# An adding DMA for the last residual: h2 written to the output first, the down stage's result added in HBM

## The chip, the cores and the metric

The kernel runs on one core of one Trainium2 chip. The metric is the device time of one execution in microseconds (us), and the median of the runs is taken. The engines are TensorE (PE in the profile, with its weight loads as PEld), VectorE (DVE), ScalarE (ACT), GpSimd (POOL) and SyncE (SP), which here only issues DMAs.

## What is computed

16 images of 64 channels x 256 positions x 4 heads, and 16 texts of 77 tokens x 256. Three layers follow each other. The first is a token mixer over the image. Its output gets the text appended, 333 tokens of 256 features a batch. The second is a gated linear attention with its own feed-forward part. The third is a feed-forward layer with fake quantization, and the change lies at its end:

```python
h = tok(x)
h = concatenate([h, txt], axis=1)
h = h + attn(layernorm(h))
h = h + ffn(layernorm(h))

def ffn(x):
    xq = act_fake_quant(x, clip_x[0])
    gate = einsum('bsh,ih->bsi', xq, weight_fake_quant(w_gate))
    up = einsum('bsh,ih->bsi', xq, weight_fake_quant(w_up))
    h = act_fake_quant(silu(gate) * up, clip_down[0])
    return einsum('bsi,hi->bsh', h, weight_fake_quant(w_down))
```

act_fake_quant scales by the largest absolute value over all batches. So the third layer can't begin before the second has ended for all 16 batches, and its down projection can't begin before gate and up have ended for all.

## The kernel before

The program has four stages, split by these two global maxima. Waits on semaphores are all written out by hand.

**Passes (0 to about 845 us).** A pipeline over the 16 batches (layers, lines 367 to 388), two batches' buffers in turn (SLOTS). Each engine walks its own fixed order of steps. A batch's result after two layers, with residual, goes into the SBUF tile h2[128, 16, 3, 256], which holds all batches (add, lines 1245 to 1250; it counts up h2_ready, which starts at 2). SP loads two batches ahead (lines 472 to 481): it waits for h0_done and xh_ready of batch j, then loads image and text of batch j + 2.

**Gate and up (about 845 to 952 us).** Eight pairs of batches. GpSimd normalizes and rounds batches 2 to 15 from h2 into zi (lines 1425 to 1436), TensorE transposes and multiplies, and the gated product stays in the SBUF tile hidden.

**Down (about 953 us to the end).** Eight pairs again. For pair i:
- ScalarE scales and rounds the pair's hidden values (round_hidden, lines 999 to 1006), writing hq.
- VectorE clips them (clip_hidden, lines 1335 to 1342, L1338 and L1342) and counts up hq_ready. It does this for pair i + 1 before it turns to pair i's results.
- TensorE multiplies with the down weights: for each batch three groups of 6 matmuls into two PSUM banks (down, lines 799 to 809). It waits for hq_ready and, since banks are reused after two pairs, for ot_ready of pair i - 2. dn_done counts the batches.
- VectorE multiplies each batch's sums by the scale and writes them from PSUM to otmp[b] (rescale, lines 1344 to 1352, L1350 and L1352); b is 0 or 1, the batch's place in its pair. It waits for dn_done of the batch and for of_ready, that is, until GpSimd has added the batch two before it, which had the same otmp[b].
- GpSimd adds otmp[b] and h2 into outbuf[b] (lines 1437 to 1444, L1442 and L1443: 256 image rows, then 77 text rows). It waits for ot_ready and for out_done[b], that is, until the output DMA of the batch two before has landed.
- SP waits for of_ready and issues two DMAs a batch from outbuf[b] to the output in HBM (lines 482 to 489, L487 and L489: 256 KB and 77 KB, in rows of 1 KB). Line 491 waits for the last ones.

SP has one queue in program order: constants, weights, the loop of loads, the loop of outputs. GpSimd's program is likewise: steps of the passes, rounding, adds. The loops of the down stage on VectorE, TensorE and ScalarE go through pair_loop (lines 390 to 396), which loops over the first six pairs by two and writes the last two out.

Of the kernel before, what the change touches and what calls it, by code (L numbers as in the profile page):

```python
# [7 lines left out]
ALU = mybir.AluOpType  # L8
# [3 lines left out]
P = 128  # L12
B = 16
C = 64
L = 256
H = 4
TXT = 77
T = L + TXT
# [16 lines left out]
PAIRS = B // 2  # L35
# [4 lines left out]
SLOTS = (0, 1)  # L40
# [25 lines left out]
def fusion_layer(nc, A, out):  # L66
    ctx = ExitStack()
    with ctx:  # L68
# [3 lines left out]
        def sem(name):  # L72
            return ctx.enter_context(nc.semaphore(name))
# [24 lines left out]
        poolz = sb("poolz", [P, 8])  # L98
# [20 lines left out]
        h2 = sb("h2", [P, B, TILES, D])  # L119
# [103 lines left out]
        outbuf = [later(TILES, D) for _ in SLOTS]  # L223
        otmp = [later(TILES, D) for _ in SLOTS]
# [96 lines left out]
        h2_ready = sem("h2_ready")  # L321
# [31 lines left out]
        hb_ready = sem("hb_ready")  # L353
        dn_done = sem("dn_done")
        ot_ready = sem("ot_ready")
        of_ready = sem("of_ready")
        amax_ready = sem("amax_ready")
        across_ready = sem("across_ready")
        x_ready = [sem(f"x_ready{s}") for s in SLOTS]
# [30 lines left out]
        def pair_loop(eng, pair):  # L390

            with eng.Fori(0, PAIRS // 2 - 1) as i:
                for par in SLOTS:
                    pair(i * 2 + par, par, True)
            for par in SLOTS:
                pair(PAIRS - 2 + par, par, par == 0)
# [24 lines left out]
        @block.sync  # L421
        def _(sp):
            def const(dst, src):
                sp.dma_start(dst, src).then_inc(const_ready, 16)

            def late(dst, src, slow=False):
                sp.dma_start(dst, src, allow_slow_non_contiguous=slow).then_inc(late_ready, 16)

            sp.dma_start(xs[0][0:C, :], A["x"][0:C, :]).then_inc(x_ready[0], 16)
            sp.dma_start(x2s[0], A["x2"][0:P, :].rearrange("p (m l) -> p m l", m=KC)).then_inc(x_ready[0], 16)  # L430
            const(w_kv, A["w_kv"])
            const(w_q, A["w_q"])
            const(bq[:, 0:1], A["bq"])
            const(raw_m.rearrange("p (a b) -> p a b", a=2), A["w_biasT"].rearrange("(a p) b -> p a b", p=P))
            const(raw_mask, A["maskT"].rearrange("(a p) b -> p a b", p=P))
            const(raw_k1, A["Wgk1T"])
            const(clips[:], A["clips"])
            const(ident[:], A["ident"])
            const(headblk[:], A["headblk"])
            const(cols[:], A["cols"])  # L440
            def weight_(dst, n):
                sp.dma_start(dst, A[n].rearrange("(k p) n -> p k n", p=P)).then_inc(w_ready, 16)

            def ffn(dst, src):
                sp.dma_start(dst, src).then_inc(ffn_ready, 16)

            late(causal[:], A["causal"])
            for c in range(8):
                late(Wgk2[16 * c:16 * c + 16, :], A["Wgk2"][:, (c // 4) * P:(c // 4 + 1) * P])
            late(obc, A["w_res"].rearrange("a h c -> a (h c)")[C:C + 1, :].rearrange("a (m p) -> p (a m)", p=P), slow=True)  # L450
            late(out_w, A["out_w"].rearrange("(k p) n -> p k n", p=P))
            late(ln_g, A["ln_g"].partition_broadcast(P))
            late(ln_b, A["ln_b"].partition_broadcast(P))
            late(b2row, A["b2"].partition_broadcast(P))
            sp.wait_ge(prep_pool, 2)
            sp.dma_start(slots[0].h1[0:TXT, 2, :], A["txt"][0:TXT, :]).then_inc(txt_ready[0], 16)
            sp.dma_start(xs[1][0:C, :], A["x"][C:2 * C, :]).then_inc(x_ready[1], 16)
            sp.dma_start(x2s[1], A["x2"][P:2 * P, :].rearrange("p (m l) -> p m l", m=KC)).then_inc(x_ready[1], 16)
            for dst, n in ((Wv, "Wv"), (Wq, "Wq"), (Wk, "Wk"), (Wg, "Wg")):
                weight_(dst, n)  # L460
            ffn(raw_g[:, 0:FC, :], A["w_gate"][0:FC * P, :].rearrange("(a p) b -> p a b", p=P))
            ffn(raw_g[0:FH, FC, :], A["w_gate"][FC * P:FF, :])
            ffn(raw_g[FH:P, FC, :], A["w_gate"][FC * P:FF, :])
            ffn(raw_u[:, 0:FC, :], A["w_up"][0:FC * P, :].rearrange("(a p) b -> p a b", p=P))
            ffn(raw_u[0:FH, FC, :], A["w_up"][FC * P:FF, :])
            ffn(raw_u[FH:P, FC, :], A["w_up"][FC * P:FF, :])
            ffn(raw_d, A["w_down"].rearrange("(a p) b -> p a b", p=P))
            for dst, n in ((Wo, "Wo"), (W1, "W1"), (W2, "W2")):
                weight_(dst, n)
            sp.dma_start(b1c[:], A["b1"]).then_inc(w_ready, 16)  # L470
            sp.dma_start(slots[1].h1[0:TXT, 2, :], A["txt"][TXT:2 * TXT, :]).then_inc(txt_ready[1], 16)
            with sp.Fori(0, PAIRS - 1) as i:
                for s in SLOTS:
                    j = i * 2 + s
                    sp.wait_ge(h0_done, j + 1)
                    sp.dma_start(xs[s][0:C, :], A["x"][bass.ds((j + 2) * C, C), :]).then_inc(x_ready[s], 16)
                    sp.dma_start(x2s[s], A["x2"][bass.ds((j + 2) * P, P), :]
                                 .rearrange("p (m l) -> p m l", m=KC)).then_inc(x_ready[s], 16)
                    sp.wait_ge(xh_ready, j + 1)
                    sp.dma_start(slots[s].h1[0:TXT, 2, :],  # L480
                                 A["txt"][bass.ds((j + 2) * TXT, TXT), :]).then_inc(txt_ready[s], 16)
            with sp.Fori(0, PAIRS) as i:
                for b in SLOTS:
                    j = i * 2 + b
                    sp.wait_ge(of_ready, j + 3)
                    ob = outbuf[b]
                    sp.dma_start(out[bass.ds(j * T, L), :].rearrange("(t p) f -> p t f", p=P),  # L487
                                 ob[:, 0:2, :]).then_inc(out_done[b], 16)
                    sp.dma_start(out[bass.ds(j * T + L, TXT), :], ob[0:TXT, 2, :]).then_inc(out_done[b], 16)  # L489
            for b in SLOTS:  # L490
                sp.wait_ge(out_done[b], 32 * PAIRS + 32)


        @block.tensor
# [517 lines left out]
        def _(dve):  # L1012
# [331 lines left out]
            def rescale(i, par, b):  # L1344
                j = i * 2 + b
                dve.wait_ge(dn_done, j + 5)
                dve.wait_ge(of_ready, j + 1)
                dve.wait_ge(sh_ready, 1)
                bank = PS[4 * par + 2 * b:4 * par + 2 * b + 2]
                tt(otmp[b][:, 0:2, :], bank[0][:].rearrange("p (a b) -> p a b", a=2),  # L1350
                   sdrow[:].unsqueeze(1).to_broadcast([P, 2, D]), ALU.mult)
                tt(otmp[b][0:TXT, 2, :], bank[1][0:TXT, 0:D], sdrow[0:TXT, :], ALU.mult).then_inc(ot_ready, 1)  # L1352
# [6 lines left out]
                for b in SLOTS:  # L1359
                    rescale(i, par, b)  # L1360

            pair_loop(dve, down)


        @block.gpsimd
        def _(pool):
# [1 line left out]
            g.memset(poolc[:], -0.5).then_inc(prep_pool, 1)  # L1368


            for n, start in enumerate((zr_ready, zt_done, xq_ready, of_ready)):
                g.memset(poolz[:, n:n + 1], 0.0).then_inc(start, 2)
            for n, start in enumerate((ot_ready, dn_done)):
                g.memset(poolz[:, 4 + n:5 + n], 0.0).then_inc(start, 4)
            for b, start in enumerate(out_done):
                g.memset(poolz[:, 6 + b:7 + b], 0.0).then_inc(start, 32)

            for w in slots:
                g.memset(w.h1[:, 2, :], 0.0)
# [45 lines left out]
            for j in range(2, B):  # L1425
                b = j % 2
                pool.wait_ge(zr_ready, j + 1)
                for t in range(TILES):
                    n = j * TILES + t
                    last = g.tensor_scalar(zy[b][:, t, :], h2[:, j, t, :], za[:, n:n + 1], zb[:, n:n + 1], ALU.mult, ALU.add)  # L1430
                last.then_inc(zyp_ready, 1)
                pool.wait_ge(zyp_ready, j - 1)
                pool.wait_ge(zt_done, j + 1)
                g.tensor_scalar(zi[b], zy[b], MAGIC, MAGIC, ALU.add, ALU.subtract).then_inc(zr_ready, 1)
                pool.wait_ge(zr_ready, j + 3)
                g.tensor_scalar(zi[b], zi[b], QMAX, -QMAX - 1.0, ALU.min, ALU.max).then_inc(zi_ready, 1)
            with pool.Fori(0, PAIRS) as i:  # L1437
                for b in SLOTS:
                    j = i * 2 + b
                    pool.wait_ge(ot_ready, j + 5)  # L1440
                    pool.wait_ge(out_done[b], i * 32 + 32)  # L1441
                    g.tensor_tensor(outbuf[b][:, 0:2, :], otmp[b][:, 0:2, :], h2[:, j, 0:2, :], ALU.add)  # L1442
                    g.tensor_tensor(outbuf[b][0:TXT, 2, :], otmp[b][0:TXT, 2, :], h2[0:TXT, j, 2, :],  # L1443
                                    ALU.add).then_inc(of_ready, 1)


# [49 lines left out]
```

## Time and profile before

| what | value |
|---|---|
| median of 3 runs | 1021.37 us (1019.77 to 1024.0) |
| the profiled execution | 1023.03 us |
| its span, first to last instruction | 1021.2 us |
| mean granted TensorE clock | 0.946 |
| TensorE busy | 899.6 us (88%) |
| VectorE busy | 686.1 us (67%) |
| ScalarE busy | 453.4 us (44%) |
| GpSimd busy | 291.1 us (29%) |
| HBM read, written | 16.20 MB, 5.46 MB |

The span is the profiled execution alone, and the 1.8 us between it and that execution's time lie around it. Busy shares are means over four stages with different limits. The profile divides the span into 40 slices of 25.5 us, each with a digit for the busy tenths. The rows below come from the views that follow single instructions: a timeline names start, duration, engine, line and operands, and in brackets how long the engine had been idle and what released it. "wts" stands for the outbuf, otmp and hq buffers, which lie in the weights' room in the last two stages; "arena" for hidden, "bank" for PSUM. Issues of DMAs stand on the queue SPq, and their duration is that of the issue, not of the transfer.

### The profile page before, as it was taken

What the parts mean: (1) busy time and instruction counts of PE and PEld (TensorE: products, weight loads), DVE (VectorE), ACT (ScalarE), POOL (GpSimd) and SP (SyncE); (2) the same over time, 40 slices, a digit from 0 to 9 for tenths busy, and PEclk for the clock granted to TensorE, in tenths of its full rate; (3) what the DMA queues carried; (4) which work ended last, traced back from release to release, by engine and by line L of the source; (5) the groups of instructions that cost most, each with busy time, mean ns of one, the idle gap of its engine ahead of it and who ended that gap; (6) DMA issues with size and microseconds to landing.
All of it is one profiled execution on the core that took longest, in us unless ns stands there. A gap on an engine that the chain in (4) does not pass through costs nothing. (4 is left out here: it accounts for less than half of the span.)

```text
span 1021.2 us, 14544 instructions
## 1 busy us (share of the span) xinstructions
PE 899.6 (88%) x4846; PEld 637.2 (62%) x4846; DVE 686.1 (67%) x1674; ACT 453.4 (44%) x838; POOL 291.1 (29%) x281
## 2 busy tenths in 40 slices
PE   4789999999999999999999999999989674777494
PEld 3566767677777777676767677777756352334252
DVE  3777677766767676767677766767645325888584
ACT  1234453535444444444353545444433124556690
POOL 2212222212131313212222212131302015994087
PEclk9799999999999999999999999999969676999698
DMA  6500000000000000000000000010000000000023
GB/s 173 152 1 19 6 24 1 25 2 24 0 24 0 24 0 24 0 24 24 0 24 0 24 0 24 0 24 0 3 1 1 1 0 1 0 0 1 12 94 110
DMA packets 18140, 22.04 MB, mean 22 GB/s; under 512 B 2765, under 2 KB 14526, under 8 KB 18110
## 3 DMA queue, kind: packets, MB, share of 16 engines
q1 hardware_dynamic: 18110, 21.66, 7.5%
q8 instruction: 16, 0.26, 0.1%
q14 instruction: 14, 0.11, 0.0%
HBM read 16.20 MB, written 5.46 MB: 21 GB/s over the span
## 5 line engine op out<-in xcount | busy, mean ns | idle before, releaser
L1391 POOL TENSOR_TENSOR arena<-arena,poolc 128x3 f32<-128x3 f32 (+1 forms) x48 | 38.8, 808 | 496.9 <-DVE arena L1098 496.9
L733 PE MATMUL bank<-wts,arena 128*128 128x256 f32 (+1 forms) x576 | 129.5, 379 | 0.7 <-ACT arena L947 0.7
L617 PE MATMUL bank<-arena,wts 128*128 128x333 f32 x384 | 120.0, 448 | 1.5 <-DVE arena L1164 0.8
L722 PE MATMUL bank<-arena,wts 128*128 128x333 f32 x384 | 115.4, 457 | 2.3 <-ACT arena L940 1.2
L733 PEld LDWEIGHTS bank<-wts,arena 128*128 128x128 f32 (+1 forms) x576 | 100.1, 176 | 24.0 <-issue 1.2
L644 PE MATMUL bank<-wts,arena 128*128 128x256 f32 x384 | 96.0, 394 | 8.2 <-DVE arena L1217 8.2
L722 PEld LDWEIGHTS bank<-arena,wts 128*128 128x128 f32 x384 | 73.6, 195 | 44.2 <-ACT arena L940 10.5
L644 PEld LDWEIGHTS bank<-wts,arena 128*128 128x128 f32 x384 | 72.1, 194 | 33.6 <-DVE arena L1217 14.8
L617 PEld LDWEIGHTS bank<-arena,wts 128*128 128x128 f32 x384 | 71.5, 190 | 30.7 <-DVE arena L1164 1.3
L1249 DVE TENSOR_TENSOR h<-bank,arena 128x256 f32 (+3 forms) x48 | 17.3, 416 | 94.7 <-PE bank L733 94.7
L947 ACT ACTIVATE arena<-bank,b1c 128x333 f32<-128x333 f32 x96 | 51.2, 534 | 41.7 <-PE bank L722 41.7
L572 PE MATMUL bank<-wts,arena 128*128 128x256 f32 x256 | 65.0, 400 | 1.7 <-ACT arena L845 1.7
L784 PE MATMUL bank<-wts,wgT 128*128 128x333 bf16 (+1 forms) x192 | 43.6, 333 | 23.4 <-DVE arena L1315 22.4
L990 ACT ACTIVATE wts<-bank,c 128x333 f32<-128x333 f32 x88 | 46.8, 541 | 38.7 <-PE bank L784 37.0
L865 ACT ACTIVATE arena<-bank,cols 128x333 f32<-128x333 f32 x32 | 18.4, 626 | 99.2 <-PE bank L603 99.2
L1315 DVE SCALAR_TENSOR_TENSOR arena<-bank,c,wts 128x333 f32 (+1 forms) x88 | 47.0, 560 | 18.7 <-ACT wts L990 17.6
L1242 DVE SCALAR_TENSOR_TENSOR arena<-arena 128x666 f32<-128x666 f32 x48 | 40.6, 846 | 26.6 <-ACT arena L947 26.6
L572 PEld LDWEIGHTS bank<-wts,arena 128*128 128x128 f32 x256 | 49.9, 199 | 10.9 <-ACT arena L845 2.3
L1116 DVE RECIPROCAL arena<-arena 128x512 f32<-128x512 f32 x16 | 53.4, 3340 | 0.0
L1223 DVE SCALAR_TENSOR_TENSOR arena<-arena,bank 128x256 f32<-128x256 f32 x48 | 20.2, 476 | 49.3 <-PE bank L644 49.3
L1403 POOL TENSOR_TENSOR arena<-arena,poolc 128x6 f32<-128x6 f32 x16 | 21.2, 1325 | 109.5 <-DVE arena L1096 109.5
L954 ACT ACTIVATE arena<-arena 128x666 f32<-128x666 f32 x48 | 36.1, 753 | 35.9 <-DVE arena L1242 35.9
(183 smaller groups left out, 1811.8 us busy)
## 6 DMA issues: line engine op xcount, KB each, us to landing
arena<-in_x SPq DMA_DIRECT2D x32, 256.0 KB, 3.4
out<-wts SPq DMA_DIRECT2D x16, 256.0 KB
wts<-in_W SPq DMA_DIRECT2D x2, 768.0 KB, 9.4
arena<-in_txt SPq DMA_DIRECT2D x16, 77.0 KB
out<-wts SPq DMA_DIRECT2D x16, 77.0 KB
arena<-in_w_down SPq DMA_DIRECT2D x1, 704.0 KB, 8.0
arena<-in_w_gate SPq DMA_DIRECT2D x1, 640.0 KB, 7.4
arena<-in_w_up SPq DMA_DIRECT2D x1, 640.0 KB, 6.8
```

Source lines behind the costliest of these rows:

```text
L572: last = mm(bank[:, c * L:(c + 1) * L], src[:, st, c * P:(c + 1) * P], ew[:, st, :], start=(st == 0), stop=(st == 1))
L617: last = mm(bk[b][:, 0:T], W[:, k, m * P:(m + 1) * P], w.xn[:, k, 0:T], start=(k == 0), stop=(k == KC - 1))
L644: last = mm(bk[b][:, (t % 2) * D:(t % 2 + 1) * D], a[:, k, t * P:(t + 1) * P], W[:, k, :], start=(k == 0), stop=(k == KC - 1))
L722: last = mm(bk[(m + 2) % 3][:, 0:T], W1[:, k, m * P:(m + 1) * P], w.xn2[:, k, 0:T], start=(k == 0), stop=(k == KC - 1))
L733: last = mm(bk[2 - t][0:n, 0:D], w.hid[:, k, t0:t0 + n], W2[:, k, :], start=(k == 0), stop=(k == MC - 1), skip_group_check=True)
L784: last = mm(bank[rows, 0:T], w_[:, k, a * P:min(FF, (a + 1) * P)], xq[par][b][:, k, 0:T], start=(k == 0), stop=(k == KC - 1))
L947: a_(w.hid[:, m, :], bk[(m + 2) % 3][:, 0:T], ACT.Identity, bias=b1c[:, m:m + 1]).then_inc(hl_ready, 1)
L990: a_(sg[u % 3], PS[2 * (u % 3)][:, 0:T], ACT.Silu, scale=c12[:, 0, a:a + 1]).then_inc(silu_ready, 1)
L1116: v.reciprocal(tq, tq).then_inc(tqr_ready, 1)
L1242: stt(hh, hh, 0.01, hh, ALU.mult, ALU.max).then_inc(lk_ready, 1)
L1315: stt(hidden[:, i, u, :], PS[2 * (u % 3) + 1][:, 0:T], c12[:, 1, a:a + 1], sg[u % 3], ALU.mult, ALU.mult).then_inc(hidn_ready, 1)
L1391: g.tensor_tensor(w.rs[:, 0, 0:n], w.pw[:, 0, 0:n], poolc[:, 0:n], ALU.pow).then_inc(sem_r, 1)
```

## The change

The residual h2 goes to the output by plain DMAs from SP. They stand behind the loop of loads, and each waits for h2_ready of its batch. GpSimd waits for all of them (base_done) before its loop over the down stage's results. That loop no longer adds. It issues two DMAs a batch from otmp[b] to the output with accumulation, so that the DMA adds what it brings to what HBM holds. VectorE's rescale waits for out_done[b], the landing of the adding DMAs two batches before, in place of of_ready. outbuf is then used only as zy, in the stage before. VectorE's loop over the pairs is written out, eight pairs. Three small memsets that gave semaphores their start values go.

```diff
-            with sp.Fori(0, PAIRS) as i:
-                for b in SLOTS:
-                    j = i * 2 + b
-                    sp.wait_ge(of_ready, j + 3)
-                    ob = outbuf[b]
-                    sp.dma_start(out[bass.ds(j * T, L), :].rearrange("(t p) f -> p t f", p=P),
-                                 ob[:, 0:2, :]).then_inc(out_done[b], 16)
-                    sp.dma_start(out[bass.ds(j * T + L, TXT), :], ob[0:TXT, 2, :]).then_inc(out_done[b], 16)
+            with sp.Fori(0, B) as j:
+                sp.wait_ge(h2_ready, j + 3)
+                sp.dma_start(out[bass.ds(j * T, L), :].rearrange("(t p) f -> p t f", p=P),
+                             h2[:, j, 0:2, :]).then_inc(base_done, 16)
+                sp.dma_start(out[bass.ds(j * T + L, TXT), :], h2[0:TXT, j, 2, :]).then_inc(base_done, 16)
+            sp.wait_ge(base_done, 32 * B)
             for b in SLOTS:
-                sp.wait_ge(out_done[b], 32 * PAIRS + 32)
+                sp.wait_ge(out_done[b], 32 * PAIRS)
...
                 dve.wait_ge(dn_done, j + 5)
-                dve.wait_ge(of_ready, j + 1)
+                if i:
+                    dve.wait_ge(out_done[b], i * 32)
                 dve.wait_ge(sh_ready, 1)
...
-            pair_loop(dve, down)
+            for i in range(PAIRS):
+                down(i, i % 2, i < PAIRS - 1)
...
-            for n, start in enumerate((zr_ready, zt_done, xq_ready, of_ready)):
+            for n, start in enumerate((zr_ready, zt_done, xq_ready)):
...
-            for b, start in enumerate(out_done):
-                g.memset(poolz[:, 6 + b:7 + b], 0.0).then_inc(start, 32)
...
+            pool.wait_ge(base_done, 32 * B)
             with pool.Fori(0, PAIRS) as i:
                 for b in SLOTS:
                     j = i * 2 + b
                     pool.wait_ge(ot_ready, j + 5)
-                    pool.wait_ge(out_done[b], i * 32 + 32)
-                    g.tensor_tensor(outbuf[b][:, 0:2, :], otmp[b][:, 0:2, :], h2[:, j, 0:2, :], ALU.add)
-                    g.tensor_tensor(outbuf[b][0:TXT, 2, :], otmp[b][0:TXT, 2, :], h2[0:TXT, j, 2, :],
-                                    ALU.add).then_inc(of_ready, 1)
+                    g.dma_start(out[bass.ds(j * T, L), :].rearrange("(t p) f -> p t f", p=P), otmp[b][:, 0:2, :],
+                                accum_op=ALU.add).then_inc(out_done[b], 16)
+                    g.dma_start(out[bass.ds(j * T + L, TXT), :], otmp[b][0:TXT, 2, :],
+                                accum_op=ALU.add).then_inc(out_done[b], 16)
```

## Rows read from the trace of the kernel before

**Rows 1.** The page: busy time by engine; POOL and clock in 40 slices.

```profile
PE 899.6 (88%) x4846; PEld 637.2 (62%) x4846; DVE 686.1 (67%) x1674; ACT 453.4 (44%) x838; POOL 291.1 (29%) x281
...
POOL 2212222212131313212222212131302015994087
PEclk9799999999999999999999999999969676999698
```

**Rows 2.** Busy time by stretch: from:to, length, then the engines by name.

```profile
core 0: us, PE busy (x) PEld busy (x) DVE busy (x) ACT busy (x) POOL busy (x), PEclk, DMA share, GB/s
...
988.00:1008.00 20.00, 16.01 (x111) 9.55 (x109) 15.54 (x19) 9.01 (x8) 17.54 (x12) 1.00 0.30 102
1008.00:1021.20 13.20, 2.29 (x16) 1.21 (x14) 2.37 (x6) 0.00 (x0) 7.75 (x8) 0.67 0.38 130
```

**Rows 3.** Timeline of POOL: start us, duration, line, operands, idle before.

```profile
1001.38 2.47 POOL L1442 TENSOR_TENSOR wts<-wts,h 128x512 f32<-128x512 f32 x1 [0.87 <-DMA out<-wts]
1003.81 1.51 POOL L1443 TENSOR_TENSOR wts<-wts,h 77x256 f32<-77x256 f32 x1
...
1008.07 1.27 POOL L1442 TENSOR_TENSOR wts<-wts,h 128x512 f32<-128x512 f32 x1 [0.84 <-DMA out<-wts]
1009.30 0.73 POOL L1443 TENSOR_TENSOR wts<-wts,h 77x256 f32<-77x256 f32 x1
```

**Rows 4.** Timeline of SP: issues of batch 10, the last issue.

```profile
1005.52 0.38 SPq L487 DMA_DIRECT2D out<-wts  x1
1006.20 0.32 SPq L489 DMA_DIRECT2D out<-wts  x1
...
1018.92 0.32 SPq L489 DMA_DIRECT2D out<-wts  x1
```

**Rows 5.** Timeline of DVE, batch 2 and from 1001 us on.

```profile
973.14 0.67 DVE L1350 TENSOR_TENSOR wts<-bank,sdrow 128x512 f32<-128x512 f32 x1
...
1001.54 1.19 DVE L1338 TENSOR_SCALAR wts<-arena 128x1998 bf16<-128x1998 f32 x1
1002.83 2.07 DVE L1342 TENSOR_SCALAR wts<-wts 128x3663 bf16<-128x3663 bf16 x1
1005.40 0.69 DVE L1350 TENSOR_TENSOR wts<-bank,sdrow 128x512 f32<-128x512 f32 x1 [0.50 <-POOL wts L1443]
1006.01 0.41 DVE L1352 TENSOR_TENSOR wts<-bank,sdrow 77x256 f32<-77x256 f32 x1
```

**Rows 6.** Timeline of PE: the first group of a batch pair; the last group.

```profile
968.64 0.72 PE L806 MATMUL bank<-wdT,wts 128*128 128x256 bf16 x5
...
973.90 0.72 PE L806 MATMUL bank<-wdT,wts 128*128 128x256 bf16 x5
...
1004.96 0.72 PE L806 MATMUL bank<-wdT,wts 128*128 128x256 bf16 x5 [1.40 <-DVE wts L1342]
...
1009.99 0.30 PE L808 MATMUL bank<-wdT,wts 64*77 64x256 bf16 x1
```

**Rows 7.** Min/median/max ns of one instruction, by line.

```profile
L1442 POOL TENSOR_TENSOR wts<-wts,h x16: 1261/1270/2907, 966.0 to 1016.2; 128x512 f32<-128x512 f32 x16
...
L1443 POOL TENSOR_TENSOR wts<-wts,h x16: 717/728/1683, 967.3 to 1017.4; 77x256 f32<-77x256 f32 x16
...
L1342 DVE TENSOR_SCALAR wts<-wts x8: 1205/2078/2772, 958.5 to 1002.8; 128x3663 bf16<-128x3663 bf16 x8
```

**Rows 8.** The queue's wait for the last outputs, the loads' landing.

```profile
SPq L491 <- DMA out<-wts: 1.4, 1, 1.4
...
arena<-in_x SPq DMA_DIRECT2D x32, 256.0 KB, 3.4
```

**Rows 9.** Last load issued by SP; first stretch's DMA rate; POOL's first add.

```profile
720.11 0.32 SPq L480 DMA_DIRECT2D arena<-in_txt  x1
...
0.00:25.50 25.50, 11.55 (x42) 9.51 (x42) 7.71 (x14) 4.82 (x12) 5.45 (x19) 1.00 0.67 173
...
966.04 1.27 POOL L1442 TENSOR_TENSOR wts<-wts,h 128x512 f32<-128x512 f32 x1 [35.02 <-DVE wts L1352]
```

More of the change, by code:

```diff
@@ L355, in fusion_layer @@
         ot_ready = sem("ot_ready")
-        of_ready = sem("of_ready")
+        base_done = sem("base_done")
         amax_ready = sem("amax_ready")
```

## The prediction, made before the change was built or run

> **What bounds the kernel now.** I begin with the page [rows 1]. TensorE is busy for 88% of the span, but GpSimd's (POOL's) last three digits of 40 are 0, 8 and 7: it sleeps, and then works almost through to the end. What changes is the down stage, from 960 us on, so the share of the whole span says little. The table by stretch [rows 2] shows that stage: in 20 us GpSimd works 17.54, VectorE 15.54 and TensorE 16.01, and from 1008 us on almost only GpSimd and the DMA queues work.
>
> The timelines show what ends last. GpSimd's adds for batch 10 begin at 1001.38 and end at 1005.32; those for batch 12, in the same buffer, begin at 1008.07, and the profile says that they waited for the output's DMA [rows 3]. SP issues batch 10's two DMAs from 1005.52 to 1006.52 [rows 4]. So a loop through one output buffer sets the pace: adds 3.94 us, 0.20 to SP, issues 1.00, landing 1.55, sum 6.69 us per pair of batches. VectorE's rescale waits in its turn for GpSimd (0.50 idle before 1005.40) [rows 5], and its clip of the next pair is late for TensorE, which waits 1.40 at 1004.96 [rows 6]. Left alone, TensorE does a pair in 973.90 - 968.64 = 5.26 us [rows 6]. So each steady pair loses 1.4 us, and TensorE ends at 1010.29, with 10.9 us behind it. Both could be won.
>
> The sum is made against the profiled execution: 1021.2 us of span in 1023.0, so 1.8 outside. That is 1.7 above the median of the three runs (1021.4); I apply the difference to the median. A measurement of this kernel can tell about 0.5% from no change, 5.1 us.
>
> **The residual's write.** It adds 32 plain DMAs, 5.46 MB, on SP. They stand behind the loop of loads, whose last issue is at 720.11 [rows 9]; so for most batches they go out in one burst. At the 173 GB/s of the first stretch [rows 9] all of it takes 32 us. In SP's queue nothing that others need stands behind them, and GpSimd, which waits for base_done, works on the rounding until 931 us and then idles 35.02 us [rows 9]. Cost 0, covered by the 211 us from 720 to 931. If the cover were gone, the burst's 32 us would be the bound, and the first adding DMA would be late.
>
> **GpSimd's adds leave.** 32 instructions go: alone 1.27 and 0.73 us a batch, beside VectorE's clip 2.47 and 1.51 [rows 3, 7]. In the clip's longer instruction the other side of that meeting falls from a median of 2.08 to at best 1.21 [rows 7]. TensorE gains this only if the new loop is shorter than its 5.26 us. The buffers outbuf drop out of the stage and with them their wait. SP's 32 issues move to GpSimd, and with them the work of issuing. Three memsets at the start, the loop that VectorE's down stage loses, and the exchanged counter cost nothing: the start waits for loads, and the stage waits for longer things. They reach neither end of the range.
>
> **The new loop.** rescale of batch j + 2 now waits until both adding DMAs of batch j have landed. Behind it on VectorE stand the other rescale and the next pair's clip, and TensorE and, through the matmuls' count, ScalarE wait for that. TensorE's own wait for ot_ready reaches two pairs back and hides. The loop is:
> - rescale, 1005.40 to 1006.42: 1.02 [rows 5].
> - To GpSimd: 0.20, as from GpSimd to SP [rows 3, 4].
> - Issuing two DMAs. No row shows GpSimd issuing one. From below: SP's 0.38 and 0.32 with 0.30 between, 1.00 [rows 4]. From above: the adds' contended 3.98 [rows 3]. I take the uncontended adds of the same tiles, being the same engine, and SP's gap: 1.27 + 0.73 + 0.30 = 2.3.
> - Slowed by the clip. The clip, two VectorE instructions, falls right behind the rescales, so on the first batch's issue in each pair. The adds lose 3.98 - 2.00 = 2.0 there [rows 3]. They read SBUF and an issue does not, so 0 is the lower bound; blocked for the clip's whole 1.19 + 1.21 [rows 5, 7], 2.4 is the upper. I take 1.0.
> - Landing after the last issue. A plain write takes 1.4 to 1.55 [rows 3, 4, 8], the lower bound. An adding DMA must also read HBM; the loads take 3.4 [rows 8]. One after the other would be 4.9, the upper bound. Read and write overlap piece by piece, so I take a load without its issue, 3.0.
> - Back to VectorE: 0.1 [rows 3, 5].
>
> Sum 7.6 us per pair against 6.7 today. Batch 2's rescale starts at 973.14 [rows 5] and needs batch 0's DMAs, long landed by then. Batch 14's starts six loops later, 973.14 + 6 x 7.6 = 1018.7. Add 1.22 to GpSimd, 2.3 for batch 14's issues, 2.3 for batch 15's, 3.0 of landing, and 0.56 from the last landing to the span's end (1019.24 + 1.4 to 1021.2) [rows 4, 8]: 1028.1. That is +6.9, so **1028.3 us** on the median. Each us of landing is worth 7, each of issue 8.
>
> First the row on contention: two engines meet, and the add takes 2.47 in place of 1.27 [rows 3]. The Trainium skill (SBUF — State Buffer, Who interferes with whom, the box on the "DVE blocks DMA" trap) says more: while VectorE runs in a two-port mode, GpSimd can't write the descriptors of a DMA at all. That speaks against this change, and by it the stall would be the upper bound; what it gives is the third rival.
>
> The Trainium skill (DMA: Bandwidth & Descriptors, Anatomy of one DMA — SWDGE (gpsimd) path) fits such a DMA as about 2.0 us plus bytes over 436 GB/s. An estimate from that page is 2.2 us for the text's DMA, and with it as landing the sum would be 5.6 us lower, 1022.7. No row here has such a DMA.
>
> **Rivals.**
> 1. *Faster: TensorE's pace is the bound.* Issuing is as cheap as on SP and landing near a plain write. It decides where the loop falls under 5.26 us, that is issue, stall and landing together under 3.9, 2.4 less than I take. TensorE would then end at 968.64 + 7 x 5.26 = 1005.5, with the one 0.5 us wait of the first pairs 1006.0; then 0.1 + 1.22 + 3.9 + 0.56 gives 1011.8, so 1012.0 us on the median. For it: the lower bounds give issue 1.0 and landing 1.5, ending at 1010.5 us. Against it: GpSimd takes longer than others over the same tile, and HBM is read too. It stays faster by 0.5% as long as the loop is under 5.8.
> 2. *An even exchange.* No stall, the rest as I take it: loop 6.6, end 973.14 + 39.6 + 1.22 + 4.6 + 3.0 + 0.56 = 1022.1, so 1022.3 us. The wait has only changed its name. For it: an issue doesn't read the tiles.
> 3. *GpSimd is shut out for the whole clip.* Stall 2.4, loop 9.0, end at 1036.5, so 1036.7 us. For it: the doubled adds [rows 3]. Against: the meeting costs 1.2 there on one add, not a whole clip. With landing at 4.9 as well it is 1050.
> 4. *The change's write doesn't lie where it says.* Not spread over the batches but in a burst from 720 us on; if it held up the passes, up to its 32 us, the time would be up to 1053. Against: no load is due after 720.11 [rows 9].
>
> **Numbers.** Forecast 0.36, rival 1 0.28, rival 2 0.22, rival 3 0.11, rival 4 0.03. Rival 2's case spans -0.5% to +0.5% (loops of 5.8 to 7.4); mine, 3 and 4 lie above it: faster 0.28, same 0.22, slower 0.50. The likeliest case's own range is 1026 to 1035. The whole range goes from near the lower bounds, 1012, to 1046, short of both landing and stall at their upper bounds.
>
> **What would show it.** In the changed profile: no add on GpSimd in the down stage; rescales of one buffer 7.6 us apart, waiting for an output DMA; GpSimd's issues at 1.3 and 0.7 us, the first one longer beside the clip; the clip's second half at 1.2 us; the last matmul later than 1010.3; all residual DMAs after 720 us, with the passes unchanged. I am wrong if the rescales come 5.3 us apart and TensorE waits for nothing (rival 1), if landing dominates past 4 us, or if the stage before 960 us gets longer.

## The result, and the profile after the change

| | before | after |
|---|---|---|
| median, us | 1021.17 | 1029.86 |
| lowest to highest, us | 1019.77 to 1024.0 | 1028.6 to 1032.71 |
| ratio after to before | | 1.0087, 95% interval 1.0068 to 1.0106 |
| span of the profiled execution, us | 1021.2 | 1028.4 |
| last matmul of the down stage ends, us | 1010.3 | 1014.9 |

The change makes the kernel 0.9% slower. The forecast was 1028.3 us and 0.50 for slower. The median before is of four runs here; the 1021.37 of the table above is that of the first three.

**Where the time went.** First the stretches up to the down stage, after and then before (columns as in [rows 2]):

```profile
720.00:745.00 25.00, 21.70 (x106) 15.96 (x104) 17.49 (x61) 9.60 (x19) 5.58 (x6) 0.94 0.57 193
745.00:845.00 100.00, 77.14 (x318) 52.17 (x318) 40.56 (x112) 29.74 (x54) 10.85 (x10) 0.77 0.02 8
...
988.00:1008.00 20.00, 17.25 (x91) 9.39 (x90) 11.39 (x16) 8.39 (x7) 12.74 (x12) 0.76 0.83 99
```

```profile
720.00:745.00 25.00, 22.00 (x108) 16.05 (x106) 17.49 (x59) 9.60 (x19) 5.75 (x5) 0.96 0.02 4
745.00:845.00 100.00, 77.48 (x318) 52.39 (x318) 40.35 (x112) 29.74 (x54) 11.20 (x10) 0.77 0.00 0
```

From 720 to 745 us the DMA engines carry 193 GB/s, before it was 4, and in both stretches TensorE and VectorE work as before, to a per cent or two. The residual's writes begin behind the last load at 719.53, 28 of the 32 go out within 24 us, and the two of batch 14 and of batch 15 follow when their h2 is ready, batch 15's at 842:

```profile
719.53 0.32 SPq L480 DMA_DIRECT2D arena<-in_txt  x1
720.41 0.42 SPq L484 DMA_DIRECT2D out<-h  x1
...
842.53 0.32 SPq L486 DMA_DIRECT2D out<-h  x1
```

So the loss lies in the down stage. Its start wanders by some us from run to run, whatever the kernel (first matmul between 957.2 and 960.9 in all profiles of this study). So I measure the stage from its first matmul to the end of the span: 61.3 us before (959.89 to 1021.2), 69.4 after (959.01 to 1028.4). VectorE's timeline in it, beside [rows 5]:

```profile
971.18 0.68 DVE L1349 TENSOR_TENSOR wts<-bank,sdrow 128x512 f32<-128x512 f32 x1
...
997.91 0.69 DVE L1349 TENSOR_TENSOR wts<-bank,sdrow 128x512 f32<-128x512 f32 x1 [3.00 <-issue]
...
998.85 1.19 DVE L1336 TENSOR_SCALAR wts<-arena 128x1998 bf16<-128x1998 f32 x1
1000.14 1.36 DVE L1340 TENSOR_SCALAR wts<-wts 128x3663 bf16<-128x3663 bf16 x1
1001.42 0.67 DVE L1349 TENSOR_TENSOR wts<-bank,sdrow 128x512 f32<-128x512 f32 x1
...
1005.32 0.69 DVE L1349 TENSOR_TENSOR wts<-bank,sdrow 128x512 f32<-128x512 f32 x1 [2.90 <-issue]
...
1016.00 0.69 DVE L1349 TENSOR_TENSOR wts<-bank,sdrow 128x512 f32<-128x512 f32 x1 [2.10 <-issue]
...
1019.80 0.69 DVE L1349 TENSOR_TENSOR wts<-bank,sdrow 128x512 f32<-128x512 f32 x1 [2.78 <-issue]
```

L1349 is the rescale, L1336 and L1340 are the clip. Batch 2 starts at 971.18 and batch 14 at 1016.00, so a pair takes 44.82 / 6 = 7.47 us. Before, the steady pairs took 6.69 [rows 3], but not all pairs did. The same six loops ended with batch 14's rescale at 1010.12, in the kernel before:

```profile
1010.12 0.69 DVE L1350 TENSOR_TENSOR wts<-bank,sdrow 128x512 f32<-128x512 f32 x1 [1.78 <-issue]
```

From 973.14 [rows 5] that is 36.98 us, or 6.16 a pair. So 7.8 of the stage's 8.1 us are in these six loops. What stands before them is 1.1 us shorter than before, and what stands behind them 1.3 us longer (12.4 against 11.1). The rescales at 997.91 and 1005.32, of the odd batches, stood still for 3.00 and 2.90 us. The profile names no releaser for them (issue); that it is the landing of the DMAs two batches before is shown below by a1 and a4, which take only this wait away. The rescale at 1001.42, of an even batch, came right behind the clip: its own buffer was free in time. So in the steady pairs only the loop through the odd batches' buffer sets the pace.

TensorE's granted clock is lower in this stretch, 0.76 where it was 1.00 [rows 2]. Its timeline has a group of five matmuls at 1.25 us, the 1.2 GHz level, after a wait of 2.12 us for the clip; at the 2.4 GHz level it took 0.72 [rows 6].

```profile
1001.56 1.25 PE L804 MATMUL bank<-wdT,wts 128*128 128x256 bf16 x5 [2.12 <-DVE wts L1340]
...
1009.36 0.30 PE L806 MATMUL bank<-wdT,wts 64*77 64x256 bf16 x1
```

This costs nothing here. Batch 13's matmuls end at 1009.66, and its rescale begins 3.2 us later, at 1012.88.

GpSimd's timeline has the other half of the loop, beside [rows 3]:

```profile
995.59 1.25 POOL L1440 DMA_DIRECT2D out<-wts  x1 [0.75 <-DVE wts L1351]
996.34 1.43 POOL L1442 DMA_DIRECT2D out<-wts  x1
999.69 1.75 POOL L1440 DMA_DIRECT2D out<-wts  x1 [1.93 <-DVE wts L1351]
1000.44 1.93 POOL L1442 DMA_DIRECT2D out<-wts  x1
...
1021.58 1.25 POOL L1440 DMA_DIRECT2D out<-wts  x1 [1.70 <-DVE wts L1351]
1022.33 1.43 POOL L1442 DMA_DIRECT2D out<-wts  x1
```

The adds are gone. A batch takes two issues, whose rows overlap: 1.25 for the image's and 1.43 for the text's, 2.18 from the first start to the last end (995.59 to 997.77). The queues of the page, beside [rows 8]:

```profile
q1 hardware_dynamic: 18110, 21.66, 7.4%
q0 software_dynamic: 5888, 5.46, 4.6%
...
out<-wts POOLq DMA_DIRECT2D x16, 256.0 KB, 4.6
```

The software queue is GpSimd's. It moves a quarter of the bytes of SP's hardware queue (5.46 of 21.66 MB) and holds the DMA engines more than half as long (4.6% against 7.4%). From the start of an issue to its landing it takes 4.6 us.

### The profile page after: what moved, and what is told of

It is laid out like the page before. It is cut to its first block, busy times and chain, and to the rows that moved or that the text cites. A ratio compares the mean times of both kernels' runs of the same rounds, so it can differ in the third digit from the quotient of the medians.

```text
span 1028.4 us, 14535 instructions
## 1 busy us (share of the span) xinstructions
PE 902.6 (88%) x4846; PEld 638.1 (62%) x4846; DVE 680.2 (66%) x1674; ACT 453.3 (44%) x838; POOL 286.3 (28%) x278
## 3 DMA queue, kind: packets, MB, share of 16 engines
q1 hardware_dynamic: 18110, 21.66, 7.4%
q0 software_dynamic: 5888, 5.46, 4.6%
## 4 chain that ended last, share of the span: by engine, by line
PE 42%; issue 31%; DVE 14%; POOL 5%; ACT 3%; SPq 2%; DMA 2%; DVEq 0%; POOLq 0%; ACTq 0%
PE bank L731 12%; PE bank L720 11%; PE bank L615 5%; PE bank L782 4%; PE bank L556 2%; POOL arena L1401 2%; DVE arena L1084 2%; POOL arena L1389 2%; DVE arena L1259 1%; PE bank L804 1%; PE bank L601 1%; DVE arena L1313 1%; DVE arena L1232 1%; PE bank L660 1%; ACT arena L938 1%
## 5 line engine op out<-in xcount | busy, mean ns | idle before, releaser
L804 PE MATMUL bank<-wdT,wts 128*128 128x256 bf16 (+1 forms) x240 | 41.3, 311 | 13.7 <-DVE wts L1340 13.7
```

The costliest lines, as they stand in the source:

```text
L804: mm(o, hq[par][:, b * FC + a, t0:t0 + n], wdT[:, a, :], start=(a == 0), stop=False)
```

## The experiments

Each kernel was timed in rounds against the kernel before on its chip; the ratios are to that. "Stage" is again first matmul to end of span.

| kernel | median us | ratio, 95% interval | stage us |
|---|---|---|---|
| changed kernel | 1029.86 | 1.0087 (1.0068 to 1.0106) | 69.4 |
| a1, a buffer for every batch | 1015.44 | 0.9948 (0.9927 to 0.9968) | 54.3 |
| a4, four buffers | 1015.8 | 0.9940 (0.9919 to 0.9960) | 54.6 |
| a2, GpSimd's DMAs don't add (residual missing from the output) | 1014.7 | 0.9935 (0.9915 to 0.9955) | 52.8 |
| a3, SP's DMAs, no adding (residual missing) | 1011.82 | 0.9914 (0.9895 to 0.9932) | 50.0 |
| b1, kernel before, a buffer for every batch | 1017.78 | 0.9974 (0.9960 to 0.9987) | 59.0 |
| b2, kernel before, plus the residual's writes | 1021.07 | 0.9997 (0.9984 to 1.0011) | 59.4 |
| b3, kernel before, VectorE's loop written out | 1021.32 | 0.9998 (0.9984 to 1.0012) | 61.8 |
| c1, adding DMAs and adds mixed | 1021.09 | 1.0004 (0.9991 to 1.0017) | 60.8 |
| c2, four buffers, last batch by add and plain write | 1012.88 | 0.9912 (0.9884 to 0.9939) | 52.8 |

**a1: is it the wait for the buffer?** My theory was the loop rescale, issues, landing, rescale through one otmp. The rival was the adding DMAs' throughput.

```diff
+        freed = arena[:].rearrange("p (r n) -> p r n", r=PAIRS)
+        def room(i, b):
+            return freed[:, i, b * TILES * D:(b + 1) * TILES * D].rearrange("p (t f) -> p t f", t=TILES)
...
-                if i:
-                    dve.wait_ge(out_done[b], i * 32)
...
-                tt(otmp[b][:, 0:2, :], bank[0]
+                tt(room(i, b)[:, 0:2, :], bank[0]
```

> The changed kernel, with a buffer of its own for every batch's rescaled sums (in the freed places of hidden), so that rescale waits for no landing; the adding DMAs stay. Theory, the wait for landing in a loop through one buffer sets the pace of 7.4 us a pair: the pace falls to TensorE's 5.26 us, VectorE's 3 us idles before every other rescale go, span about 1014 us against 1028.4. Rival, the adding DMAs' own throughput: in the down stage the DMA engines are 0.77 to 0.83 busy at 88 to 99 GB/s, so 682 KB a pair takes some 5.7 us and the landings fall behind the issues: rescales at 5.3 us, last landing late, span about 1018. Second rival, GpSimd's issues are the bound: they take 4.9 us of 7.4, so no change to 1028 only if they grow when crowded.

Measured: span 1013.7, where the theory said 1014. The table by stretch, what VectorE waited for in the down stage (us, times, longest), and the timelines of GpSimd's issues and VectorE's clip:

```profile
988.00:1008.00 20.00, 16.96 (x116) 10.20 (x115) 11.99 (x20) 7.88 (x7) 19.81 (x18) 1.00 1.11 141
```

```profile
DVE arena L1351 <- PE bank L810: 11.5, 9, 3.0
```

```profile
986.20 2.46 POOL L1442 DMA_DIRECT2D out<-arena  x1
987.42 2.16 POOL L1444 DMA_DIRECT2D out<-arena  x1
989.10 2.57 POOL L1442 DMA_DIRECT2D out<-arena  x1
989.84 2.80 POOL L1444 DMA_DIRECT2D out<-arena  x1
```

```profile
990.16 1.19 DVE L1340 TENSOR_SCALAR wts<-arena 128x1998 bf16<-128x1998 f32 x1
991.46 1.24 DVE L1344 TENSOR_SCALAR wts<-wts 128x3663 bf16<-128x3663 bf16 x1
```

VectorE's rescales now wait for TensorE alone, and the pace is 5.26 us. So the buffer's wait was the whole loss of 8.7 us and some 5 us more, since the ratio is 0.9948 to the kernel before.

GpSimd is busy with issues for 19.81 of 20 us, since each row has grown from 1.25 or 1.43 to more than 2 us. Most of this is the clip. The image's issue of 989.10 would end at 990.35, inside the clip's first half, and ends at 991.67, 0.3 us behind it. The text's of 989.84 ends at 992.64, with the clip's second half (992.70), and the next image's issue stands right behind. This begins with the third batch (973.30, 2.40 us). Behind the last clip, which ends at 997.96, the image rows fall to 1.76, 1.95, 1.65 and 1.25. What lengthens the first three of these isn't known.

The rival's sign, a landing that falls behind, isn't there. Landing takes 5.7 us instead of 4.6 from the start of the issue, and the issue's own row grew by about as much. The DMA share of 1.11 at 141 GB/s doesn't show full engines either: a share above 1 can't be busy time alone, and the rate is mostly that of TensorE's pace, 682 KB in 5.26 us, or 130 GB/s. Where the adding DMAs' own limit lies, no run shows.

**a4: how many buffers are enough?**

```diff
+                ob = (otmp, outbuf)[i % 2][b]
-                if i:
-                    dve.wait_ge(out_done[b], i * 32)
+                if i > 1:
+                    dve.wait_ge(out_done[2 * (i % 2) + b], i // 2 * 32)
```

> The changed kernel with four buffers for the rescaled sums (otmp and the idle outbuf in turn), so that rescale waits for the landing of four batches before in place of two. Theory, only the reuse of a buffer after one pair sets the pace: a batch needs 1.0 for the rescale, 0.7 to GpSimd, 1.2 to the second issue and some 5.5 until it has landed, 8.4 us, less than the 10.5 us of two pairs at TensorE's pace; span as with a buffer for each batch, about 1014 us. Rival, the adding DMAs queue up behind each other (DMA engines at 1.1 of 16 in that run's stage): landings fall behind, rescale waits again, span 1018 or more.

Four do as well as sixteen (stage 54.6 against 54.3; the profiled span is 1015.5, since its stage began at 960.9). outbuf, which the change left idle, is all that was missing. The 1.1 in the expectation is the share of 1.11 above.

**a2 and a3: adding or queue?** a2 drops accum_op from GpSimd's DMAs, a3 issues them on SP.

```diff
-                                accum_op=ALU.add).then_inc(out_done[b], 16)
+                                ).then_inc(out_done[b], 16)
```

> The changed kernel with GpSimd's DMAs writing in place of adding (so the residual is not in the output); queue, buffers and waits stay. Theory, the adding makes the landing long: from 2.9 us after the last issue to about 1.6 us, loop 7.4 - 1.3 = 6.1 us a pair, 1028.4 - 9 = 1019 us of span, and the DMA engines' share falls from 0.8 to about 0.3. Rival, the software queue itself makes it long: landing stays at 2.9 us, pace 7.4, span 1028, share still high.

> As the run before with plain writes, but issued from SP, GpSimd idle in the down stage (the residual is not in the output). Theory, hop 0.2, issues 1.0, landing 1.5 and rescale 1.0 make a loop of 3.9 us, below TensorE's 5.26: pace 5.26, span about 1012 us. Rival, landing depends on neither queue nor adding: pace stays above 5.9 us.

The pages' rows for a2's queue and issues:

```profile
q0 software_dynamic: 2048, 5.46, 1.4%
...
out<-wts POOLq DMA_DIRECT2D x16, 256.0 KB, 2.5
```

With the same bytes on the same queue, landing falls from 4.6 to 2.5 us after the start of the issue, the packets from 5888 to 2048, and the engines' time to less than a third. So adding costs 2.1 us of latency and three times the engines' time. Both queue and buffers were kept, so this is shown. A part of it is in the issues: two of them alone take 2.18 us when adding and 1.30 when not (1001.93 to 1003.23 in a2). The loop then takes 5.7 us (986.70 to 992.42 in the timeline below, 6.1 expected), still above TensorE's 5.26. The profiled span is 1011.3 us where I expected 1019: I had counted a shorter landing alone, and the issues and the tail became shorter too (stage 52.8 against 69.4). On SP the loop falls below TensorE's pace: a3's rescales come at 985.32 and 990.57, and none waits for a landing. Its profiled span is 1007.3, where I expected 1012; the other three executions had 1009.4 to 1011.2. Neither a2 nor a3 could replace the kernel, since the residual isn't in their output. Timelines of VectorE and GpSimd in a2:

```profile
986.70 0.69 DVE L1349 TENSOR_TENSOR wts<-bank,sdrow 128x512 f32<-128x512 f32 x1 [0.25 <-DMA out<-wts]
...
989.65 1.19 DVE L1336 TENSOR_SCALAR wts<-arena 128x1998 bf16<-128x1998 f32 x1
990.95 1.21 DVE L1340 TENSOR_SCALAR wts<-wts 128x3663 bf16<-128x3663 bf16 x1
992.42 0.69 DVE L1349 TENSOR_TENSOR wts<-bank,sdrow 128x512 f32<-128x512 f32 x1 [0.26 <-DMA out<-wts]
```

```profile
988.41 0.74 POOL L1440 DMA_DIRECT2D out<-wts  x1 [1.44 <-DVE wts L1351]
989.14 1.81 POOL L1441 DMA_DIRECT2D out<-wts  x1
990.94 1.18 POOL L1440 DMA_DIRECT2D out<-wts  x1
992.12 0.56 POOL L1441 DMA_DIRECT2D out<-wts  x1
```

These rows also show what GpSimd's issue meets. Alone, the text's takes 0.56 us (992.12). The one that starts at 989.14, half a us before the clip, ends at 990.95, 0.1 us behind the clip's first half: 1.81 us. The image's behind it would end at 991.68, inside the clip's second half, and ends with it at 992.12: 1.18 in place of 0.74. So in these rows an issue that would end during one half of the clip can't end before that half does. The Trainium skill (SBUF — State Buffer, Who interferes with whom) says this of GpSimd's descriptors and VectorE's two-port modes, and this trace agrees: 1.25 us more beside 1.19 us of clip. In the changed kernel the loss is smaller. The image's issue of 999.69 would end at 1000.94, inside the clip's second half (1000.14 to 1001.50), and ends with it at 1001.44. That is half a us more, which the text's issue behind it takes over: 1.75 and 1.93 in place of 1.25 and 1.43. The clip loses little beside an issue: its second half takes 1.36 here and 1.24 in a1, against 1.21 alone.

**b1: the same cure for the kernel before.** GpSimd's adds write into a1's rooms, and its wait for out_done goes.

```diff
-                    pool.wait_ge(out_done[b], i * 32 + 32)
-                    g.tensor_tensor(outbuf[b][:, 0:2, :], otmp[b][:, 0:2, :], h2[:, j, 0:2, :], ALU.add)
+                    g.tensor_tensor(room(i, b)[:, 0:2, :], otmp[b][:, 0:2, :], h2[:, j, 0:2, :], ALU.add)
```

> The kernel before with a buffer of its own for every batch's sum (in the freed places of hidden), so that GpSimd's adds wait for no output DMA; all else stays. Theory, before the change the loop adds, issue, landing was the bound at 6.7 us a pair: now GpSimd's adds alone, 2.47 + 1.51 + 1.26 + 0.72 = 5.96 us a pair, so 0.7 x 6 less and no wait at the end, span about 1015 us. Rival, the adds contended by the clip are the bound, and the DMA's wait stood beside it: no change, 1021.

Faster by 0.26%, less than half of what I expected. Timelines of VectorE, GpSimd and TensorE:

```profile
977.77 0.67 DVE L1354 TENSOR_TENSOR wts<-bank,sdrow 128x512 f32<-128x512 f32 x1
...
990.45 0.67 DVE L1354 TENSOR_TENSOR wts<-bank,sdrow 128x512 f32<-128x512 f32 x1
```

```profile
978.97 2.97 POOL L1445 TENSOR_TENSOR arena<-wts,h 128x512 f32 x1 [0.71 <-DVE wts L1356]
```

```profile
1003.22 1.25 PE L810 MATMUL bank<-wdT,wts 128*128 128x256 bf16 x5 [1.98 <-DVE wts L1346]
```

Two pairs take 12.68 us, 6.34 each, not 5.96. In every second pair the add beside the clip grew on, from 2.47 to 2.97, and GpSimd idled only 0.71 us in two pairs. So here GpSimd's adds and the clip that they meet are the bound. A second part of the miss is TensorE's clock: after an idle of 1.98 us most of its last pair runs at 1.2 GHz (1.25 us for the group at 1003.22, where 0.72 is the time at 2.4 GHz). It ends at 1011.35, not about 1008.5, and the last two rescales wait for it. How much of the missing time is which, no run separates.

So the adding DMA, given four buffers, looks like the better way by some 3 us: the ratios are 0.9940 (0.9919 to 0.9960) for a4 and 0.9974 (0.9960 to 0.9987) for b1. Their intervals just touch, and the clock of b1's last pair may be a part of the difference.

**b2 and b3: the rest of the change by itself.** b2 puts the change's base loop into the kernel before, ahead of the outputs. b3 writes out VectorE's loop there.

> The kernel before with the residual's 32 plain DMAs put behind the loop of loads on SP and waited for before the outputs, which then overwrite them: the base write alone. Theory, hidden: passes and gate-and-up stage as before, ratio to before within 0.3% of 1. Rival, the burst from 720 us on holds up the passes (loads of instructions, HBM): the stretch from 720 to 845 us gets longer, up to 26 us, and the changed kernel's loss comes partly from there.

> The kernel before with VectorE's loop of the down stage written out, as the change has it, and nothing else. Theory: no difference, within 0.3% of before. Rival, the written-out code changes the pace of the stage (loop instructions gone, other instructions to load): one or two us either way.

Neither can be told from before. The burst is hidden, and the written-out loop costs and gains nothing that these runs can tell. b2's profiled execution took 1018.4 us, but the median of its 10 runs is 1021.07: one profile is not a time.

**c1: both ways mixed.** Even batches as in a1, odd ones as in b1, to load neither GpSimd nor the DMA engines fully.

> A buffer for every batch, and the two ways mixed: the even batch of each pair as in the changed kernel (residual written ahead, adding DMAs from GpSimd), the odd one as before (GpSimd adds, SP writes plainly). Theory: GpSimd's work a pair is 1.8 to 2.7 us of issues and 2.0 to 3.5 of adds, below or at TensorE's 5.26, the DMA engines carry half the adding, and the last batch ends by add and plain write, 5.5 us after its rescale as in the kernel before with buffers, not 7.7 as with adding DMAs: span about 1012 us, ahead of both kernels and of the buffers alone (1013.7). Rival, issues and adds on one engine both meet the clip and delay each other: GpSimd is the bound at over 6 us a pair, span 1017 or more.

The span is 1019.6, so my theory was 8 us off. The rival had the loss but the wrong engine for it. Timelines of VectorE and GpSimd:

```profile
987.96 4.16 DVE L1351 TENSOR_SCALAR wts<-wts 128x3663 bf16<-128x3663 bf16 x1
992.04 0.67 DVE L1358 TENSOR_TENSOR arena<-bank,sdrow 128x512 f32<-128x512 f32 x1
...
999.28 0.67 DVE L1358 TENSOR_TENSOR arena<-bank,sdrow 128x512 f32<-128x512 f32 x1
```

```profile
988.58 1.80 POOL L1453 TENSOR_TENSOR arena<-arena,h  x1
989.80 1.24 POOL L1454 TENSOR_TENSOR arena<-arena,h  x1
993.78 1.61 POOL L1448 DMA_DIRECT2D out<-arena  x1 [2.74 <-DVE arena L1360]
```

The clip's second half takes 4.16 us where it takes 1.21 alone, and ends 1.1 us behind GpSimd's second add (991.04). GpSimd then idles 2.74 us for VectorE. By these rows it isn't GpSimd that pays here but VectorE, which becomes the bound at 6.4 to 7.2 us a pair. It is the adds that hold it up: beside a1's issues alone, which filled GpSimd, the same half took 1.24. So a GpSimd that adds can cost VectorE as much as the reverse, here 2.95 us on one instruction.

**c2: the end.** a4 with batch 15 alone added by GpSimd and written by SP.

```diff
+            pool.wait_ge(ot_ready, B + 4)
+            ob = outbuf[1]
+            g.tensor_tensor(ob[:, 0:2, :], ob[:, 0:2, :], h2[:, B - 1, 0:2, :], ALU.add)
+            g.tensor_tensor(ob[0:TXT, 2, :], ob[0:TXT, 2, :], h2[0:TXT, B - 1, 2, :], ALU.add).then_inc(of_ready, 1)
```

> The changed kernel with four buffers, and only the very last batch finished as before the change: GpSimd adds it, SP writes it plainly. Theory, behind the last rescale an adding DMA costs 7.9 us to the end of the span (0.7 to the issue, 2.2 of issue, then landing and the end of the software queue), two adds and a plain write 5.5 us: about 2 us less than the run with four buffers, 1013.5 us where that had 1015.8. Rival, the end is set by the adding DMAs of the batch before, which queue up at a DMA share of 1.1, or by what the software queue costs at the end of the program whatever came last: no difference from that run.

As expected: stage 52.8 against 54.6, and 1012.88 us is the best of the versions that have the residual in the output, 0.9% under the kernel before. The intervals of c2's and a4's ratios overlap, so the gain of c2 over a4 rests on the two profiles. From the end of the last rescale to the end of the span they have 7.9 us (a4) and 6.1 (c2, where I expected 5.5, since its adds took longer than alone). GpSimd's adds, and SP's last issue:

```profile
1005.52 1.88 POOL L1459 TENSOR_TENSOR wts<-wts,h 128x512 f32<-128x512 f32 x1
1006.74 1.33 POOL L1460 TENSOR_TENSOR wts<-wts,h 77x256 f32<-77x256 f32 x1
```

```profile
1008.62 0.42 SPq L493 DMA_DIRECT2D out<-wts  x1
```

From the last issue's end (1009.04) to the end of the span (1011.5) are 2.5 us. In the changed kernel they are 4.6 (1023.76 to 1028.4).

## Why the prediction was right, point by point

The mechanism was the one forecast: VectorE's rescale waits for the landing of an adding DMA in a loop through one buffer, and a1 and a4, which take only that wait away, take away the whole loss. The time was 1.6 us off. The terms of the loop, for the odd batches (997.91 to 1005.32):

| step | forecast | measured |
|---|---|---|
| rescale | 1.02 | 1.02 |
| to GpSimd's issue | 0.20 | 0.76 |
| two issues, alone | 2.3 | 2.18 |
| more, beside the clip | 1.0 | 0.50 |
| landing, and back to VectorE | 3.1 | 2.95 |
| sum | 7.6 | 7.41 |

- *The hop* was mis-sized. I took SP's 0.20; GpSimd needs 0.7 to 0.8 from the rescale's end to the start of its DMA row, in all batches but the second (1.0). For its adds it needed about 0.2 (1011.14 to 1011.36 in the kernel before), so this goes with the DMA, not with the engine.
- *The issues* are near the uncontended adds that stood in for them, by luck: the two rows overlap (starts 0.75 apart), which the adds don't.
- *The clip's share* was right in kind and too high, and it fell on the odd batches, not on the first of each pair as I wrote: their rescale stands right before the clip. Rival 3 had the right kind of stall: in a2 an issue did lose a whole half of the clip. Its price doesn't follow, since what counts is how far the issue's end is pushed back, here 0.5 us.
- *Landing* by the nearest row of a DMA that reads HBM, 3.0, came out in size. That read and write overlap, the reason given for it, no run shows. The lower landing of 2.2 us that stands beside the sum, and its 1022.7 us, are not borne out: 2.95 with the way back to VectorE. Against a plain write's 1.4 [rows 8] the adding is what made the loop long. a2 confirms it: its plain DMA on the same queue landed about 1.4 us after the last issue's end (990.95 to 992.42, with the way back).
- *The end of the span* hides three errors that cancel. Batch 2's rescale started 2.0 us earlier than I assumed, in part since the stage itself began 0.9 earlier, in part since the clip no longer meets GpSimd's adds (its second half at 970.06 takes 1.21, and before it took a median of 2.08 [rows 7]). Six loops were 0.8 shorter. And the tail from batch 14's rescale took 12.4 us, not 9.4. I had batch 15's issues right behind batch 14's, but the two buffers run 3.8 us out of phase, and the software queue ends 1 us later than SP's. This bears on the verdict too. By the prediction's own division a loop of up to 7.4 us is still no change, and the loop measured 7.41 to 7.47. That the kernel came out 0.9% slower, and so near the forecast, is owed in part to luck: the tail's 3.0 us made up for the earlier start and the shorter loops.

Rival 1 (TensorE's pace) failed on issue and landing: it wanted issue, stall and landing under 3.9 us together, and they were 5.6. It became true in a1, which no longer waits. Rival 2's lack of any stall didn't hold (7.41 against its 6.6). Rival 4, the residual's burst, cost nothing (b2). Where cost was put at 0, b2 and b3 bear it out for the burst and the written-out loop; the memsets were not tested alone. TensorE's last matmul came later, at 1014.9, as forecast.

What the prediction didn't see is that the change itself was a gain with a fault: it freed outbuf and then had two buffers where four were there to be had.

## What to carry to other kernels

When work moves from an engine into a DMA, its buffer stays in use until the DMA has landed. Add up write, hop, issue and landing, divide by the pace of one result, and give the stage that many buffers before judging the DMA. Here that is 8.4 us (a4's expectation) by 2.63, or 3.2, so four. Look at what GpSimd's instructions meet on VectorE: an issue can be held up until the clip ends and hardly costs the clip anything, while an add and the clip delay each other, and either can be the one that pays. And try a plain DMA as the program's last; here it took 1.8 us off the stage.

## What the runs showed of the hardware that I had not expected

- An adding DMA took 5888 packets where a plain one of the same bytes and queue took 2048, and 4.6% of the engines' span against 1.4%.
- With landing no longer awaited, GpSimd's issue rows grew from 1.25 to about 2.5 us and filled the engine (a1: 19.81 of 20 us), mostly since each ended with a half of VectorE's clip or stood behind one that did.
- VectorE's clip, 1.21 us alone, took 4.17 at the worst beside GpSimd's adds (c1), and at most 1.36 beside adding issues alone.
- GpSimd started a DMA 0.7 to 0.8 us after what released it, and an add 0.2 us after; SP started a DMA after 0.2.
